# Moving the next batches' projection steps between the rounds of a causal attention layer, and one causal mask within VectorE's program

**Profile.** The page is one execution under the profiler, slowest core; times in us unless marked ns, Lnnn a source line. Parts: engine busy times, 40 slices in busy tenths (PEclk is TensorE's granted clock), DMA queues, the critical chain, the costliest instruction groups (busy, mean ns, idle before and its releaser), DMA issues.

```text
span 1519.1 us, 27267 instructions
## 1 busy us (share of the span) xinstructions
PE 1436.0 (95%) x10368; PEld 541.1 (36%) x10368; DVE 756.3 (50%) x2014; ACT 1270.0 (84%) x1584; POOL 323.1 (21%) x471
## 2 busy tenths in 40 slices
PE   3899999999999999999999999999999999999999
PEld 3222222236666532212222222223222322365656
DVE  6565665445667622422432442346766654454543
ACT  2899999985555579999999999999999999856564
POOL 3334342100021303301401420114343421000000
PEclk8899999999999999999999999999999999999999
DMA  5442524100000211221230231132414232000000
GB/s 182 125 134 59 148 51 134 49 1 1 0 1 22 74 40 44 69 72 25 67 93 25 67 93 25 46 100 54 144 50 134 71 114 49 1 11 12 8 14 14
DMA packets 67774, 92.10 MB, mean 61 GB/s; under 512 B 6320, under 2 KB 43440, under 8 KB 67504
## 3 DMA queue, kind: packets, MB, share of 16 engines
q1 hardware_dynamic: 67140, 89.59, 20.4%
q10 hardware_dynamic: 492, 0.66, 0.2%
HBM read 48.55 MB, written 41.68 MB: 59 GB/s over the span
## 4 chain that ended last, share of the span: by engine, by line
PE 32%; ACT 19%; issue 13%; DVE 2%; ACTq 0%; POOL 0%; POOLq 0%; DVEq 0%
ACT probs L811 19%; PE PS L653 10%; PE PS L572 7%; PE PS L595 5%; PE PS L665 5%; PE PS L482 2%; PE PS L487 1%; PE PS L500 1%; PE PS L622 0%; PE PS L637 0%; PE PS L496 0%; DVE QS L1104 0%; DVE rest L1106 0%; ACT guess L778 0%; PE PS L477 0%
## 5 line engine op out<-in xcount | busy, mean ns | idle before, releaser
L811 ACT ACTIVATE probs<-PS 128x1024 f32<-128x1024 f32 (+2 forms) x1152 | 1019.8, 1077 | 37.7 <-PE PS L595 29.6
L572 PE MATMUL PS<-probs,V 128*9 128x512 f32 (+3 forms) x5120 | 588.0, 531 | 16.5 <-DVE oT L1161 6.2
L595 PE MATMUL PS<-EQ,EK 64*128 64x512 bf16 (+3 forms) x2560 | 391.6, 352 | 42.6 <-ACT probs L811 12.4
L595 PEld LDWEIGHTS PS<-EQ,EK 64*128 64x128 bf16 x2560 | 101.0, 93 | 540.3 <-ACT probs L811 486.0
L850 ACT ACTIVATE probs<-PS 128x512 f32<-128x512 f32 x208 | 122.0, 597 | 138.2 <-PE PS L653 137.8
L1161 DVE STREAM_TRANSPOSE oT<-PS 128x512 f32<-128x512 f32 x96 | 68.7, 716 | 269.3 <-PE PS L572 269.0
L653 PE MATMUL PS<-probs,w_ffn 128*128 128x512 f32 x320 | 145.6, 594 | 0.0
L572 PEld LDWEIGHTS PS<-probs,V 128*9 128x9 f32 x5120 | 76.8, 88 | 184.1 <-issue 139.5
L653 PE MATMUL PS<-QS,w_ffn 128*128 128x512 f32 x288 | 135.3, 596 | 0.0
L1646 POOL TENSOR_SCALAR_AFFINE_SELECT probs<-probs 128x512 f32<-128x512 f32 (+1 forms) x106 | 63.2, 600 | 301.6 <-ACT probs L811 301.6
L1577 POOL TENSOR_TENSOR turn_a<-nq 128x256 f32<-128x256 f32 x88 | 55.6, 661 | 327.2 <-DVE nq L1085 326.5
(11 more groups left out here) (153 smaller groups left out, 980.7 us busy)
## 6 DMA issues: line engine op xcount, KB each, us to landing
EQ<-q_rows SPq DMA_DIRECT2D x96, 224.0 KB
EK<-k_rows SPq DMA_DIRECT2D x94, 224.0 KB
q_rows<-QS SPq DMA_DIRECT2D x22, 384.0 KB, 2.9
k_rows<-QS SPq DMA_DIRECT2D x22, 384.0 KB, 3.0
q_rows<-QS SPq DMA_DIRECT2D x22, 256.0 KB, 2.3
k_rows<-QS SPq DMA_DIRECT2D x22, 256.0 KB, 2.3
q_rows<-QS SPq DMA_DIRECT2D x22, 128.0 KB, 1.8
k_rows<-QS SPq DMA_DIRECT2D x22, 128.0 KB, 1.8
```

The costliest lines, as they stand in the source:

```text
L572: ins = nc.tensor.matmul(O_sums[BLOCK * h:BLOCK * h + D + 1, off:GW], V[:, k % 2, i, HH * (r % HGS) + h, :], probs[:, slot, col:col + GW - ...
L595: ins = nc.tensor.matmul(PS[:, unit.bank + j, col:col + w], EK[rows_of, r % 2, pair, i * P:(i + 1) * P], EQ[rows_of, r % 2, pair, c * GW + ...
L811: nc.scalar.activation(probs[:, unit.slot:unit.slot + unit.banks, 0:unit.width], PS[:, unit.bank:unit.bank + unit.banks, 0:unit.width], AC ...
```

**Timings so far.**

| | before |
|---|---|
| median of 3 runs (lowest to highest) | 1521.61 us (1521.01 to 1521.83) |
| profiled execution, time / span | 1520.78 us / 1519.1 us |
| mean granted TensorE clock | 0.992 |
| busy share of the span: TensorE matmul (PE) | 95% |
| ScalarE (ACT) | 84% |
| VectorE (DVE) | 50% |
| GpSimd (POOL) | 21% |

**Reference program.**

```python
x = x + 0.5 * ffn(layernorm(x))
x = x + attn(layernorm(x))
x = x + 0.5 * ffn(layernorm(x))

def ffn(x, ...):
    h = rms(x, n1_w)
    q, k, v = rms(heads(h @ wq.T), qn_w), rms(heads(h @ wk.T), kn_w), heads(h @ wv.T)
    scores = where(causal, q @ k.T * 8 ** -0.5, -inf)
    ao = (softmax(scores) @ v) @ wo.T
    ao[:, :, :32] = 0
    x = x + ao
    xf = rms(x, n2_w)
    wts = renormalised top 2 of softmax(xf @ gate_w.T)
    moe = wts[0] * o0(xf) + wts[1] * o1(xf) + wts[2] * o2(xf) + wts[3] * o3(xf)
    moe[:, :, :32] = 0
    return x + moe
```

**Change tried.** Only the causal layers' cycles change. The order of fills for a batch that is not begun ahead (`WHOLE`) is that of before. Batches 2, 3, 10 and 11 (`begins_ahead`) now get X and Q0 of their first half in the last round of the cycle two before their own; the ten other fills then stand three to a round in rounds 0 to 2 and one in round 3 (`BEGUN`). Cycle 8 has its two output products Y at turns (2, 0) and (3, 1). In causal cycles the row statistics of the batch two ahead (`rows_1`, `rows_2`) and their root on ScalarE move from round 3 to round 1, its `normalise` from (3, 3) to (2, 0). VectorE's mask of step 7 now stands between the drain at step 6 and the work behind it, no longer at step 7.

```diff
--- before.py
+++ after.py
@@ -177,8 +177,17 @@
     return plan
 
 
-IN_MASKED_ROUNDS = (("X", 0), ("Q0", 0), ("Q1", 0), ("V", 0), ("X", 1), ("Q0", 1), ("Q1", 1), ("QT", 0), None, ("KT", 0),
-                    ("QT", 1), ("KT", 1), ("V", 1))
+
+
+WHOLE = {(0, 0): "X0", (0, 1): "Q00", (0, 2): "Q10", (0, 3): "V0", (1, 0): "X1", (1, 1): "Q01", (1, 2): "Q11", (1, 3): "QT0",
+         (2, 1): "KT0", (2, 2): "QT1", (2, 3): "KT1", (3, 0): "V1"}
+BEGUN = {(0, 0): "Q10", (0, 1): "V0", (0, 2): "X1", (1, 0): "Q01", (1, 1): "Q11", (1, 3): "QT0", (2, 1): "KT0", (2, 2): "QT1",
+         (2, 3): "KT1", (3, 0): "V1"}
+
+
+def begins_ahead(k):
+
+    return k in (2, 3, 2 * B + 2, 2 * B + 3)
 
 
 def fills_of(cycle):
@@ -188,13 +197,17 @@
     if cycle + 1 < CYCLES and cycle + 1 != B:
         k = cycle + 1
         if LAYERS[cycle // B][1]:
-            fills = {divmod(n, 4): (what[0], k, what[1]) for n, what in enumerate(IN_MASKED_ROUNDS) if what}
+            fills = {turn: (what[:-1], k, int(what[-1])) for turn, what in (BEGUN if begins_ahead(k) else WHOLE).items()}
+            if begins_ahead(k + 1):
+                at = ((3, 2), (3, 3)) if cycle == 2 * B else ((3, 1), (3, 2))
+                fills |= {at[0]: ("X", k + 1, 0), at[1]: ("Q0", k + 1, 0)}
         else:
             fills = {(0, 1): ("X", k, 0), (0, 2): ("Q0", k, 0), (0, 3): ("Q1", k, 0), (1, 0): ("V", k, 0), (1, 1): ("X", k, 1),
                      (1, 2): ("Q0", k, 1), (1, 3): ("Q1", k, 1), (2, 0): ("V", k, 1), (2, 1): ("QT", k, 0), (2, 2): ("KT", k, 0),
                      (3, 0): ("QT", k, 1), (3, 1): ("KT", k, 1)}
     if B <= cycle - 1 < 2 * B:
-        fills |= {(3, 2): ("Y", cycle - 1, 0), (3, 3): ("Y", cycle - 1, 1)}
+        at = ((2, 0), (3, 1)) if cycle == 2 * B else ((3, 2), (3, 3))
+        fills |= {at[a]: ("Y", cycle - 1, a) for a in range(2)}
     if cycle in (B - 1, CYCLES - 1):
         fills |= {(2, 0): ("W", cycle, 0), (3, 0): ("XS", cycle, 0), (3, 1): ("R", cycle, 0)}
     return fills
@@ -797,8 +810,10 @@
                     return half_root(k, r - 1)
                 k = cycle + 2
                 if k < CYCLES and k not in (B, B + 1) and r == 3:
-                    if n == (4 if causal else 1):
+                    if n == 1 and not causal:
                         return rows_root(k)
+                if k < CYCLES and k not in (B, B + 1) and r == 1 and n == 4 and causal:
+                    return rows_root(k)
                 return None
 
             def attend(run):
@@ -1312,7 +1327,7 @@
                     if r in (1, 2) and turn == 3 and not LAYERS[k // B][1]:
                         rope_half(k, r - 1)
                 if projects:
-                    if (r, turn) == (0, 2):
+                    if (r, turn) == ((0, 0) if causal and begins_ahead(k) else (0, 2)):
                         normalise(k, 1)
                     if r in (0, 1) and turn == 3 and causal:
                         reduce_half(k, r)
@@ -1325,16 +1340,16 @@
                     normed(cycle, 0)
                 if (r, turn) == (3, 3) and cycle in (B - 1, CYCLES - 1):
                     weights(cycle, 0, 0)
-                if (r, turn) == (3, 1) and B <= cycle - 1 < 2 * B:
+                if (r, turn) == ((0, 3) if causal else (3, 1)) and B <= cycle - 1 < 2 * B:
                     for a in range(2):
                         turn_outputs(cycle - 1, a, a, s["yT_ready"])
                 k = cycle + 2
                 if k < CYCLES and k not in (B, B + 1):
-                    if (r, turn) == ((3, 0) if causal else (2, 3)):
+                    if (r, turn) == ((1, 0) if causal else (2, 3)):
                         rows_1(k)
-                    if (r, turn) == (3, 1):
+                    if (r, turn) == ((1, 1) if causal else (3, 1)):
                         rows_2(k)
-                    if (r, turn) == (3, 3) and LAYERS[(cycle + 1) // B][1]:
+                    if (r, turn) == ((2, 0) if begins_ahead(k) else (3, 3)) and LAYERS[(cycle + 1) // B][1]:
                         normalise(k, 0)
 
             def attend(run):
@@ -1359,8 +1374,10 @@
                             mask(r, 3)
                         if turn is not None:
                             work(cycle, hg, turn)
-                        if n and not (causal and n in (2, 3)):
+                        if n and not (causal and n in (2, 3, 7)):
                             mask(r, n)
+                        if causal and turn == 1:
+                            mask(r, 7)
                         if turn is not None:
                             work_after(cycle, hg, turn)
                         if n == divides_1 and r > first * HGS:
```

**Effect.** About level: a run takes 0.17% more time than it did.

| | before | after |
|---|---|---|
| median of 16 runs each, taken together (lowest to highest) | 1521.97 us (1521.01 to 1523.12) | 1524.71 us (1523.52 to 1525.91) |
| ratio to before, 95% interval | | 1.0017 [1.0011, 1.0024] |
| span of the profiled execution | 1519.1 us | 1523.3 us |

The change makes the kernel 2.7 us slower, outside the range that was given and on the other side of the forecast.

A forecast was written before the change was run, and what follows sets the result against it. TensorE and ScalarE were taken to share the bound, the limit changing over within a projecting cycle. Fills out 6.4, fills in -3.6, root's move +0.5: 3.3 us net gain, so 1518.3 us, between 1512.5 and 1523.

The forecast's parts named there:

- ScalarE's order in round 1: Round 1, rows' exponential at step 5: possible ScalarE stall of 1.5 us in four cycles, 1524.3 us; chance of slower 0.10.
- the root's move: Rows' root from the ACT-fuller round 3 into round 1: some tenths gained each time, 0.5 us in the sum.
- TensorE's ring of scores as the cushion: Round 1: a 1.5 us ScalarE stall in each of four cycles runs the three-unit PSUM ring dry, adding 6 us.
- The fills taken out of rounds 0 and 1: Cycles 1, 2, 9, 10: removing one X and one Q0, 1.75 us, gains about 1.6 us a cycle, 6.4 in four.
- The fills put into round 3: Cycles 0, 1, 8, 9: of 1.75 us added, 0.86 fits PE's gap and 0.9 is cost, 3.6 in four.
- the tighter engine changes over between TensorE and ScalarE: Projecting cycles: PE has no gap in round 1, ACT waits 0.88 us; around round 3 PE has a 0.86 us gap.
- The mask of step 7: VectorE's mask of step 7 moves by one step; claimed to give nearly nothing.

**Why the prediction was wrong.**

**The cause of the measured outcome.** The change is 2.7 us slower because it put the rows' root on ScalarE in round 1, directly behind the root of the half. Both use one buffer, `guess`; VectorE uses up the half's root only at step 5, behind a transpose of attention sums that waits for TensorE. ScalarE's 16-column exponential, 0.21 us of work, waits 1.54 us for that, and the score exponentials of step 6 and later wait behind it. It happens in four cycles. With that root two steps later in the same round, VectorE's use of it one turn later and all the rest of the change kept, the kernel took 1519.17 us against 1524.71: 5.5 us less. With the statistics and the root alone moved to round 1 in the kernel before, with the root directly behind the half's, it took 1526.83 against 1521.78: 5.05 us more, of which the profile shows 4.0 in the rounds (4.87 in the four rounds 1, less 0.84 given back in the rounds 3) and the rest ahead of them, in a later start. Counted over the rounds, the kernel with the root two steps later is 5.5 us shorter than the changed one, 5.4 of it in those four rounds 1, and 3.1 us shorter than the kernel before (2.6 by the medians). So the stall costs 5.5 us, what else the change does wins about 3, and the rounds of the change are 2.4 us longer, beside 2.7 by the medians.

**The step that failed: which way ScalarE's order in round 1 would go.** The prediction named this very wait as the strongest way to the slower side, with 1.5 us in each of four cycles and a time of 1524.3 us. The waits were 1.54 us and the time 1524.71. But the sum left it out, as if it were a matter of chance, and even booked 0.5 us of gain for the root's move (with the root in round 1 of the kernel before, round 3 did give back 0.20 to 0.22 us in each of four cycles). It was not a matter of chance: the exponential waits for `root_used` of the root before it, and VectorE's program has the use of the half's root at step 5, behind `take_sums`. The timeline of the kernel before shows it in cycle 1's round 1, where the root was to go (ScalarE's exponential of step 6; VectorE's transpose and the last use of the half's root):

```profile
140.67 1.04 ACT L811 ACTIVATE probs<-PS 128x1024 f32<-128x1024 f32 x1
```

```profile
140.80 0.72 DVE L1161 STREAM_TRANSPOSE oT<-PS 128x512 f32<-128x512 f32 x1 [1.38 <-PE PS L572]
142.04 0.29 DVE L969 SCALAR_TENSOR_TENSOR ri<-better,guess 128x128 f32<-128x128 f32 x1
```

An exponential placed ahead of step 6 would have had to wait from about 140.8 until the last use ends at 142.33 us, 1.5 us, and that could be read before the change ran. It belonged in the sum, which would then have been 1524.3 us, and the chances would have turned round. That this comes so near to 1524.71 is partly luck, as the other terms of the sum were off in both directions (below): without the stall 1518.3 us was forecast and 1519.17 measured, but 2.0 us of that gain are the mask's, which was put at nothing, and only 1.0 the moved fills'.

The Trainium skill says in "DVE: scalar operands, raw-bit mode, write accounting and state across instructions", section 5 ("Flops that outlive an instruction"): "The DVE's queue is one in-order queue". The trace agrees: in cycle 1 after the change ScalarE had finished the half's root at 141.46 us, and VectorE's first instruction on it started at 144.68 us, as the transpose in front of it (144.04 us, 0.72 us long) was ending.

**TensorE's ring of scores as the cushion.** The prediction said that a stall of 1.5 us would run the PSUM ring of three units dry and come through whole, 6 us in all. A part of it is caught: with the stall, round 1 takes 19.02 us and without it 17.54, 1.48 us in cycles 1 and 9, and 1.22 to 1.23 in cycles 0 and 8, where that round has four fills and not three. In the kernel before with the root alone moved, all four of these rounds have four fills, and each grew by 1.21 to 1.22. That TensorE does a part of the extra fill while ScalarE stands is the likely reason, but no run tests it. So 5.4 of 6.2 us of waits came through.

**The fills taken out of rounds 0 and 1.** Mis-sized. 1.75 us of TensorE's work in a stretch that seemed bound by TensorE was to give 1.6 us a cycle, as ScalarE had 0.9 us idle in each round to use up. It gave 0.84 to 0.87. Round 1, which lost a transpose of 0.65 us, gave 0.52: TensorE is busy 17.40 of the 17.54 us that are left, and ScalarE 17.16. The miss is in round 0, which lost a Q product of 1.1 us and gave 0.32 to 0.35. ScalarE's idle time was not used up there: it went from 1.06 us of 18.26 to 1.00 of 17.94 (cycle 2), and TensorE is idle for 0.28. Of ScalarE's 1.00 us, 0.52 is a new wait for the scores of step 4, behind the first fill, which is now a Q product of 1.13 us and was a transpose of 0.66. (Cycle 2's round 0, before and after, length, then busy us of PE, PEld, DVE, ACT and POOL.)

```profile
186.93:205.19 18.26, 18.12 (x164) 5.72 (x156) 10.26 (x20) 17.20 (x22) 8.72 (x17) 1.00 0.22 53
```

```profile
191.13:209.07 17.94, 17.66 (x164) 5.24 (x160) 11.29 (x21) 16.94 (x21) 8.70 (x16) 1.00 0.22 52
```

So the order of the fills inside the round seems to have eaten part of the gain; no run tests another order.

**The fills put into round 3.** Nearly right. 1.75 us of TensorE's work was to cost 0.9 us and cost 0.54 with the root gone from that round, which by itself gave back 0.21, so about 0.75 if the two add up. In cycle 8, which got the same two fills and its two output products Y at other turns, the cost was 0.5 us. So the forecast's 6.4 - 3.6 + 0.5 = 3.3 us became 3.4 - 2.1 - 0.3 = 1.0 by rounds; the 2.1 has the root's gain in it, and the last term is small losses in rounds 2. That the tighter engine changes over between TensorE and ScalarE from round to round was right. The kernel without the stall and with the mask at its old place took 1520.56 us, 1.2 below before, which is not clear of the noise.

**The mask of step 7.** Called worth nearly nothing, it gave 1.6 us alone by the medians (1520.15 against 1521.78), 2.0 by rounds, where the moved fills gave 1.0. The kernel before shows a wait of TensorE for that mask of 1.0 us in each round 2. In the list of waits it is one of the smallest, and what counts is its place: the matmul that waits stands ahead of the next scores. The Trainium skill, in "TensorE: Matmul & The Clock Gate", part "Step-by-step: what each phase is for", says that matmuls stay in program order and only weight loads are pulled ahead. The trace agrees: after the last scores matmul of step 9 TensorE stood idle for 0.98 us, and the fill and the scores behind the waiting product started only after that product did.

**What to carry to other kernels.**

Before moving an instruction that shares a buffer with another, read on the consumer's timeline when the buffer is used up, and put the wait into the sum, not into the range: an instruction of 0.2 us on an engine that is 95% busy cost 1.2 to 1.5 us each time because what released it stood behind a transpose on another engine. Two steps of distance took the cost away. And where two engines' busy times are within 5% of each other, price a move of work well below its own length (here 1.75 us of TensorE's work gave 0.86 us in the rounds that lost it and cost about 0.75 in the round that got it), check which wait stands at each place of the round, and look first at the short waits that stand ahead of the bound engine's next input.

**What the runs showed that was not expected.**

Away from the first cycle, a round with the same work repeats within some 0.05 us from cycle to cycle and from kernel to kernel, and mostly within 0.02 (18.26, 18.06, 18.08 in cycles 2 and 10 before), so that effects of 0.3 us a round, too small for a few runs of 1520 us, are settled by one profile of each kernel. What varies is the first round, by up to 1.1 us, once cycle 4 (119.36 us in one kernel, 119.00 or 119.01 in the others), and the start of the attention by up to 1.9 us (42.11 to 43.99), which makes a single span a worse witness than the sum of its rounds.

The first two go with TensorE's granted clock. Round (0, 0) took 20.43 and 20.26 us in the two kernels where its mean granted clock was 0.80 and 0.81, and 19.37 to 19.48 us in the four where it was 0.85 or 0.86. Round (4, 0) took 0.35 us more in the one kernel where its mean granted clock was 0.94 and not 1.00. So before a difference in one round is put down to an edit, look at the granted clock of that round.
